# Row maxima of two attention stages: half groups, another lead, and the split of the rows on GpSimd

**Profile.** The page is one execution under the profiler, slowest core; times in us unless marked ns, Lnnn a source line. Parts: engine busy times, 40 slices in busy tenths (PEclk is TensorE's granted clock), DMA queues, the critical chain, the costliest instruction groups (busy, mean ns, idle before and its releaser), DMA issues. The chain is left out here.

```text
span 2800.1 us, 37219 instructions
## 1 busy us (share of the span) xinstructions
PE 2122.3 (76%) x13727; PEld 783.9 (28%) x13727; DVE 2019.7 (72%) x3286; ACT 1532.7 (55%) x2156; POOL 439.8 (16%) x353
## 2 busy tenths in 40 slices
PE   5478888887988483666666666664799999999984
PEld 2233333332433383222222122121122222222212
DVE  3478888863564252795895895994899999999933
ACT  4336666664455262553544554553077777777784
POOL 0100000000000345262261361361000000000000
PEclk8679999998999686898898898897599999999996
DMA  4531111113000021001001001002001010111003
GB/s 126 141 117 45 42 57 45 42 37 101 1 0 0 25 63 48 1 0 45 0 0 45 0 0 45 0 0 62 28 25 38 26 38 27 37 32 36 26 18 92
DMA packets 101101, 105.76 MB, mean 38 GB/s; under 512 B 28408, under 2 KB 72792, under 8 KB 100576
## 3 DMA queue, kind: packets, MB, share of 16 engines
q1 hardware_dynamic: 98880, 99.27, 12.1%
q0 software_dynamic: 2048, 4.20, 0.5%
HBM read 49.25 MB, written 52.56 MB: 36 GB/s over the span
## 5 line engine op out<-in xcount | busy, mean ns | idle before, releaser
L556 DVE TENSOR_REDUCE m_cat<-ps 128x1 f32<-128x512 f32 (+3 forms) x1824 | 1037.1, 628 | 118.6 <-PE ps L435 49.9
L528 ACT ACTIVATE work<-ps 128x1024 f32<-128x1024 f32 (+3 forms) x896 | 786.5, 932 | 438.4 <-PE ps L466 262.8
L435 PE MATMUL ps<-work 50*128 50x512 bf16 (+3 forms) x1792 | 538.5, 380 | 165.6 <-DVE m_cat L556 80.9
L497 PE MATMUL ps<-work 128*32 128x512 f32 (+3 forms) x3584 | 441.4, 565 | 0.9 <-ACT work L528 0.5
L1648 POOL TENSOR_TENSOR work<-work 128x1024 f32<-128x1024 f32 x128 | 301.2, 2353 | 427.4 <-DVE work L1601 412.7
L435 PEld LDWEIGHTS ps<-work 50*128 50x128 bf16 x1792 | 138.8, 93 | 694.9 <-DVE m_cat L556 575.3
L1601 DVE TENSOR_TENSOR_SCAN work<-ps,work 128x512 f32<-128x512 f32 x256 | 315.5, 1251 | 18.6 <-ACT ps L1503 4.3
L466 PE MATMUL ps<-work 53*128 53x512 bf16 (+3 forms) x1792 | 297.3, 360 | 15.7 <-ACT work L528 8.7
L1420 PE MATMUL ps<-work,w_ident 128*128 128x512 f32 x512 | 254.7, 620 | 71.3 <-POOL work L1648 71.0
L1503 ACT ACTIVATE ps<-work,a_neg 128x512 f32<-128x512 f32 x256 | 176.5, 693 | 94.6 <-DVE work L1601 85.4
L1413 PE MATMUL ps<-bc_parts,w_bc_sel 96*128 96x512 bf16 x256 | 82.6, 406 | 130.7 <-ACT work L1509 66.3
(11 more groups left out here) (255 smaller groups left out, 2314.3 us busy)
## 6 DMA issues: line engine op xcount, KB each, us to landing
scratch_o<-work SPq DMA_DIRECT2D x64, 256.0 KB, 2.1
work<-scratch_k SPq DMA_DIRECT2D x128, 100.0 KB
work<-scratch_q SPq DMA_DIRECT2D x128, 100.0 KB
scratch_q<-work SPq DMA_DIRECT2D x96, 128.0 KB, 2.4
scratch_k<-work SPq DMA_DIRECT2D x96, 128.0 KB, 2.4
w_W<-in_W SPq DMA_DIRECT2D x2, 2048.0 KB
work<-scratch_o SPq DMA_DIRECT2D x16, 256.0 KB, 4.8
v_tok<-scratch_o SPq DMA_DIRECT2D x16, 256.0 KB, 5.4
```

What stands on the lines that cost most here:

```text
L435: mm = nc.tensor.matmul(dst[:, 0:width], q_cols(p, 2 * pr + par, qt * P, P)[rows, :], KP[p][rows, pr, half * CH:half * CH + width], start= ...
L497: mm = nc.tensor.matmul(OB[32 * j:32 * j + 32, off:CH], VP[p][:, kc, j, :], src, start=(kc == 0), stop=(kc == lastk[qh]))
L528: nc.scalar.activation(EB[slot_at[n]][pr][:, :, off:CH], SB[pr][:, :, off:CH], ACT.Exp, scale=SCALE).then_inc(sems["exp_done"], 1)
L556: nc.vector.tensor_reduce(dst, SA[(2 * i + par) % 3][:, 0:width], AX.X, ALU.max).then_inc(sems["scores1_read"], 1)
```

**Old kernel.**

| | before |
|---|---|
| median of 3 runs | 2801.23 us |
| the profiled execution's own time | 2801.85 us |
| its span in the profile | 2800.1 us |
| TensorE busy | 2122.3 us (76%) |
| VectorE busy | 2019.7 us (72%) |
| ScalarE busy | 1532.7 us (55%) |
| GpSimd busy | 439.8 us (16%) |
| maxima, L556 (1824 VectorE instructions) | 1037.1 us |
| exponentials, L528 (896 ScalarE instructions) | 786.5 us |
| mean TensorE clock granted | 0.902 of full speed |

**Computes.**

```python
# first attention (causal), in block 1
scores = einsum('bhqd,bhkd->bhqk', q, k) / sqrt(HD)
scores = where(causal, -inf, scores)
attn = einsum('bhqk,bhkd->bhqd', softmax(scores), v)

# second attention (masked keys), in block 4
def masked_attn(tok_mask):
    key_mask = concatenate([ones((Bx, REG), bool), tok_mask], axis=1)
    l = where(key_mask[:, None, None, :], logits, -inf)
    return einsum('bhqk,bkhd->bqhd', softmax(l), v)
x_pos, x_neg = masked_attn(pos), masked_attn(~pos)
reg_out = (x_pos[:, :REG] + x_neg[:, :REG]) * 0.5
tok_out = where(pos[:, :, None, None], x_pos[:, REG:], x_neg[:, REG:])
```

**Change tried.** In the second attention a group's queries are two units of 512: maxima, rows and the waits for them go by unit. The query tile is laid out by halves for that, and its load writes two pieces per row. In the first attention the unit stays the whole group. The items run at a fixed distance ahead of the passes: 34 items in the first attention, 28 in the second. The turning of a unit's maxima stands behind the first item of the next unit, on TensorE and VectorE, and has a place of its own in the ring of banks. The four instructions of the split move from VectorE to GpSimd, and SyncE sends each part when it is there.

```diff
-        QW = GH * S + GH * XQ
+        QW = 2 * GH * (CH + XQ)
...
+            UNITS = 1 if causal else 2
+            s1, NI = [], []
+            for unit in range(UNITS):
+                for pr in range(2):
+                    for qt in range(unit * QT // UNITS, (unit + 1) * QT // UNITS):
...
-            LEAD = 10
+            LEAD = NP1 + 10 if causal else NI[0] + 11
             plan = [[] for _ in range(2 * NQ)]
-            items = [(1, i) for i in range(LEAD, NP1)] + [None, (1, NP1), None] + [(2, i) for i in range(LEAD)]
-            for n, item in enumerate(items):
-                if item:
-                    plan[n * 2 * NQ // len(items)].append(item)
+            for n in range(NP1):
+                plan[n * 2 * NQ // NP1].append(divmod(LEAD + n, NP1))
+
+            RING = NU + UNITS
+            TURN = 2
...
-            def sp_rows(sp, gi, p):
-                sp.wait_ge(sems["m_split"], gi + 1)
+            def sp_rows(sp, gi, p, unit):
+                v = UNITS * gi + unit
                 for t in range(3):
+                    sp.wait_ge(sems["m_part"], 3 * v + t + 1)
                     for r in (HR + t, RT + HR + t):
-                        sp.dma_start(QF[p][r:r + 1, 0:NM * P], m_parts[0:NM, p, t, :]).then_inc(m_rows[p], 16)
+                        dst = QF[p][r:r + 1, Q_HALF[unit]:Q_HALF[unit] + NM[unit] * P]
+                        sp.dma_start(dst, m_parts[0:NM[unit], v % 2, p, t, :]).then_inc(m_rows[unit][p], 16)
...
             def sp_step(sp, gi, p, rows, load):
+                if UNITS == 2:
+                    sp_rows(sp, gi, p, 1)
                 for o in range(NO - 1):
                     sp_store(sp, gi, o)
                 if rows:
-                    sp_rows(sp, gi + 1, (p + 1) % NB)
+                    sp_rows(sp, gi + 1, (p + 1) % NB, 0)
...
+            def pe_turn(pe, gi, unit):
+
+                at = turn_at(gi, unit)
+                bank_free(pe, at)
+                pe.wait_ge(sems["m_ready"], UNITS * gi + unit + 1)
+                nc.tensor.transpose(SA[at % 3][:, 0:P], m_col[:, :], w["ident"][:, :]).then_inc(sems["m_turned"], 1)
...
+                unit, at = part_of(i)
+                if at == 1 and gi + unit > 0:
+                    pe_turn(pe, *before(gi, unit))
...
             def pe_scores(pe, gi, p, k, n):
-                if n == 0:
-                    pe.wait_ge(m_rows[p], k * MROWS)
                 qh, kc, off, diag = s2[n]
+                if kc == 0 and qh < UNITS:
+                    pe.wait_ge(m_rows[qh][p], k * MROWS)
...
+                if at == 0 and v > 0:
+                    dve_turned(dve, *before(gi, unit))
+                if at == NI[unit] - 1:
+                    dve.wait_ge(sems["scores1_read"], gi * NU + 2 * i + 2)
+                    nc.vector.tensor_tensor(m_col[:, 0:NM[unit]], m_cat[:, v % 2, 0, 0:NM[unit]],
+                                            m_cat[:, v % 2, 1, 0:NM[unit]], ALU.max).then_inc(sems["m_ready"], 1)
+
+            def dve_turned(dve, gi, unit):
+                v = UNITS * gi + unit
+                dve.wait_ge(sems["m_turned"], v + 1)
+                nc.vector.tensor_scalar(m_neg[:, v % 2, 0, :], SA[turn_at(gi, unit) % 3][0:40, 0:P], -1.0, None,
+                                        ALU.mult).then_inc(sems["m_read"], 1)
+
+            def pool_split(pool, gi, p, unit):
+
+                v = UNITS * gi + unit
+                neg, rest = (m_neg[:, v % 2, i, :] for i in range(2))
+                parts = [m_parts[:, v % 2, p, t, :] for t in range(3)]
+                pool.wait_ge(sems["m_read"], v + 1)
+                nc.gpsimd.tensor_copy(parts[0], neg).then_inc(sems["m_part"], 1)
+                pool.wait_ge(sems["m_part"], 3 * v + 1)
+                nc.gpsimd.tensor_tensor(rest, neg, parts[0], ALU.subtract).then_inc(sems["m_chain"], 1)
+                pool.wait_ge(sems["m_chain"], v + 1)
+                nc.gpsimd.tensor_copy(parts[1], rest).then_inc(sems["m_part"], 1)
+                pool.wait_ge(sems["m_part"], 3 * v + 2)
+                nc.gpsimd.tensor_tensor(parts[2], rest, parts[1], ALU.subtract).then_inc(sems["m_part"], 1)
...
                 def _(pe):
-                    for i in range(NP1 + 1):
-                        t["pe_max"](pe, 0, 0, 1, i)
                     for i in range(LEAD):
-                        t["pe_max"](pe, 1, 1, 1, i)
+                        t["pe_max"](pe, i // NP1, i // NP1, 1, i % NP1)
...
-                    for g in range(NB, GROUPS):
-                        pool.wait_ge(sems["pv_done"], (g - NB + 1) * NQ)
-                        pool_v(pool, g, g % NB)
+                    for g in range(GROUPS):
+                        t["pool_split"](pool, g, g % NB, 0)
+                        if 0 < g <= GROUPS - NB:
+                            pool.wait_ge(sems["pv_done"], g * NQ)
+                            pool_v(pool, g + NB - 1, (g - 1) % NB)
+                        if t["UNITS"] == 2:
+                            t["pool_split"](pool, g, g % NB, 1)
```

More of the change, by code:

```diff
@@ L125, in build @@
         bc_parts = sb("bc_parts", [6 * DS, S], BF16)
-        m_cat = sb("m_cat", [P, 2, 40])
+        m_cat = sb("m_cat", [P, 2, 2, 40])
         m_col = sb("m_col", [P, P])
-        m_neg = sb("m_neg", [40, 2, P])
-        m_parts = sb("m_parts", [40, 3, 3, P], BF16)
+        m_neg = sb("m_neg", [40, 2, 2, P])
+        m_parts = sb("m_parts", [40, 2, 3, 3, P], BF16)
         small = sb("small", [P, 2, 160])
@@ L283, in build, with q_cols, q_halves @@
         assert 2 * S * 7 >= NB * QW
-        def q_cols(p, j, at, n):
-            return QF[p][:, j * S + at:j * S + at + n]
         def x_cols(p, j):
-            return QF[p][:, GH * S + j * XQ:GH * S + (j + 1) * XQ]
+            return QF[p][:, GH * CH + j * XQ:GH * CH + (j + 1) * XQ]
         def attention(tag, causal):
             NX = 0 if causal else 1
[L297 to L305, removed]
+            Q_HALF = (0, GH * CH + NX * GH * XQ)
+            def q_cols(p, j, at, n):
+                at = Q_HALF[at // CH] + j * CH + at % CH
+                return QF[p][:, at:at + n]
+            def q_halves(p, j):
+                return QF[p][:, 0:2 * Q_HALF[1]].rearrange("p (h n) -> p h n", h=2)[:, :, j * CH:(j + 1) * CH]
+            UNITS = 1 if causal else 2
[3 more added lines that the diff above has]
+                    for qt in range(unit * QT // UNITS, (unit + 1) * QT // UNITS):
+                        for half in range(2):
+                            width = min(CH, P * (qt + 1) - CH * half) if causal else CH
+                            if width > 0:
+                                s1.append((pr, qt, half, width, causal and width == P * (qt + 1) - CH * half))
+                if NX and unit == 0:
+                    s1.append(("x", None, None, CH, False))
+                NI.append(len(s1) - sum(NI))
             NP1 = len(s1)
@@ L328, in attention @@
             NEX = ex_at[-1] + 2
-            assert len(regular) % 2 == 0 and NU % 3 == 0
+            assert len(regular) % 2 == 0
             def after_scores(n, pr):
@@ L343, in after_values, with part_of, before, bank_at @@
                 return regular[k] + 1 - (NQ if k < 0 else 0)
-            LEAD = 10
+            LEAD = NP1 + 10 if causal else NI[0] + 11
             plan = [[] for _ in range(2 * NQ)]
-            items = [(1, i) for i in range(LEAD, NP1)] + [None, (1, NP1), None] + [(2, i) for i in range(LEAD)]
-            for n, item in enumerate(items):
-                if item:
-                    plan[n * 2 * NQ // len(items)].append(item)
+            for n in range(NP1):
+                plan[n * 2 * NQ // NP1].append(divmod(LEAD + n, NP1))
+            RING = NU + UNITS
+            TURN = 2
+            def part_of(i):
+                return (0, i) if i < NI[0] else (1, i - NI[0])
+            def before(gi, unit):
+                return (gi, unit - 1) if unit else (gi - 1, UNITS - 1)
+            def bank_at(g, i, par):
+                unit, at = part_of(i)
+                return g * RING + unit * (2 * NI[0] + 1) + 2 * at + par + (1 if at else 0)
+            def turn_at(g, unit):
+                return g * RING + 2 * NI[0] + 1 + TURN if unit + 1 < UNITS else (g + 1) * RING + TURN
+            def bank_free(pe, at):
+                if at < 3:
+                    return
+                g, r = divmod(at - 3, RING)
+                unit, r = (0, r) if r < 2 * NI[0] + 1 else (1, r - 2 * NI[0] - 1)
+                if r == TURN:
+                    if g + unit > 0:
+                        pe.wait_ge(sems["m_read"], UNITS * g + unit)
+                else:
+                    pe.wait_ge(sems["scores1_read"], g * NU + unit * 2 * NI[0] + (r + 1 if r < TURN else r))
             sems = {k: sem(f"{tag}_{k}") for k in (
-                "scores1", "x_half", "scores1_read", "m_ready", "m_turned", "m_chain", "m_split",
+                "scores1", "x_half", "scores1_read", "m_ready", "m_turned", "m_read", "m_chain", "m_part",
```

(61 more changed lines are left out.)

**Effect.** The edit saved 1.8% of the run time.

The changed kernel takes 2749.12 us (median of 4 runs, 2747.37 to 2750.39) against 2800.98 us of the kernel before on the same chip. The ratio is 0.9818, with a 95% interval from 0.9801 to 0.9835: about 52 us faster. The span of the profiled execution fell from 2800.1 to 2745.6 us.

The account below looks back on a forecast made before the run. VectorE was taken to bound the second attention, with no engine full in the first. From 2801 us, 44 (of 47 counted for the second attention's period and end) and 19 for the first came off: 2738 us, range 2715 to 2772.

Parts of the forecast that it names:

- VectorE bounds the second attention: Second attention: VectorE is the bound, busy 96 us of 100, against TensorE 92 and ScalarE 75.
- 42.0 us per group, 33 us in all: Second attention: with the transpose read without a wait, the period falls 2.2 us from 44.2; 33 us over 15 groups.
- A shorter lead pays behind the last maximum, 14 us: End of second attention: 15 passes instead of 23 behind the last maximum, 8 fewer at 1.8 us, about 14 us saved.
- 19 us in the first attention: First attention: some 2 us less on VectorE returns 1 to 1.5 us of TensorE idling per group; 16 groups, about 19 us.
- The rows should about fit, with little to spare: First attention: GpSimd's four smaller instructions and the row transfers about fit the some 7 us between transpose and scores.
- The way to the slower side: Both attentions: late rows stall TensorE 3 us at 48 hand-overs, costing 144 us against 63 gained, near 2882 us; slower 0.07.

**Why the prediction was right, and where its sum was not.**

The forecast was 2738 us, in a range of 2715 to 2772; 2749.12 us was measured. It summed three gains, 63 us: 33 from a shorter period in the second attention, 11 more (of 14) from a nearer end of it, 19 from the first attention. The two stages gave 52.5 us in the trace. Terms used below: an item is two score matmuls whose maxima VectorE takes, a half pass is one of the places over which a group's items are spread, the lead is the number of items that run ahead of the passes, and the row chain combines, turns and splits a unit's maxima.

**The main cause.** The row chain no longer stops the two engines that share the ring of banks: the split left VectorE, and the transpose stands behind the next unit's first item, so that neither engine waits for the transpose in the steady groups and no empty places are needed around it. That took 24.0 us from the first attention (525.8 to 501.7) and, in a run with whole groups and 43 items ahead as before and the rest as changed, 23.3 us from the second (771.2 to 747.9). Half groups and their shorter lead add only 5.2 us to the second attention's 28.5. How much of the 23.3 us is the split's and how much the deferred transpose's, no run separates; in half groups the split's place was worth 26.0 us.

**"VectorE bounds the second attention": right.** It is busy 95 to 96 us of 100 in both kernels, and 26.0 us came back there when the split was put back on VectorE.

**"42.0 us per group, 33 us in all": the step that failed.** The period fell from 44.32 to 43.58 us, 0.74 instead of 2.2, so about 11 us over 15 groups. The step was to count instructions and to say that the transpose, read an item later, is read without a wait. The read itself has no wait; the wait moved behind it. The transpose takes one of three banks, the next pair needs both banks of the pair before, and VectorE, signalled per pair, idles 0.29 us, twice per group. The one half pass in 34 without an item costs 0.53 us, and the pair that closes the first unit still 0.46, which the sum had left out although it was 0.49 us before. 42.0 + 0.58 + 0.53 + 0.46 = 43.57 us. With each matmul of an item signalling by itself, the period fell to 43.08 and the kernel to 2736.89 us: the pauses behind the reads were mostly the signal's, not TensorE's limit. Half groups also double the chain: in whole groups with the rest of the change the period was 42.82 us.

**"A shorter lead pays behind the last maximum, 14 us": right.** From the last maximum to the last copy's end the time went from 43.2 to 26.6 us (2681.2 to 2724.4 before, 2644.9 to 2671.5 after), 16.6 less. With 43 items ahead again, all else as changed, the kernel took 2767.00 us and the second attention 16.8 us more. The first exponential came 20 us sooner after the stage's start (51.7 against 72.1 us); that is the same gain seen from the other end, not a second one, as VectorE's work is the same in any order: with 43 items ahead its last maximum stood 718.0 us after the stage's start, with 28 ahead 716.7.

**"19 us in the first attention": near in size by luck, wrong in cause.** The forecast took it from relief of VectorE. With the split back on VectorE this stage lost only 3.0 us of 24.0, within what it varies between traces of the same code (3.8 us). What relief there was went for the most part into waits for rows, 4.5 us against 0.2. What matters is the order, and its two parts paid only together in these runs:

| first attention, us | empty places | one item in each half pass |
|---|---|---|
| transpose right behind the group's last item, split on VectorE | 525.8 (before) | 537.1 |
| transpose behind the next group's first item, split on VectorE | not run | 504.7 |
| transpose behind the next group's first item, split on GpSimd | 540.6 | 501.7 (after) |

The empty places, three of 27 that were kept free of items around the row chain, hid the wait of the chain: without them TensorE idled 1.70 us before each transpose, and in 12 of 13 groups the granted clock then fell to 0.50 to 0.59. The one group without that fall had a period of 29.55 us, against about 30.95 in the others and 29.94 before: by it, the clock is what made the even order alone slower, and without the fall it would have gained a little, though far less than with the deferred transpose (28.4 us with the split on VectorE too). Deferring the transpose takes that wait away, and then the empty places are bare loss: VectorE idled 2.56 us in them. The table's empty cell leaves open how much of 540.6 would go with the split on VectorE; some of it stands in a few long groups with late rows, where the clock fell too.

**"The rows should about fit, with little to spare": right, but not free.** In the first attention TensorE waited 4.5 us for rows between 200 and 560 us, 0.2 with the split on VectorE, and one such wait, 1.37 us at 507.03 us, had the clock at 0.50 behind it; in the second, no wait for rows is on the list between 2200 and 2600 us. The way to the slower side, 3 us of stall at each of 48 hand-overs, did not come.

**What to carry to other kernels.**

When a small dependent chain crosses two engines that also share a ring of buffers, place its middle step behind the next independent item on both engines, and only then close the gaps that were left for it; each alone made this kernel's first attention slower, closing the gaps by 11 us (through a clock that fell behind the new pause) and the deferred transpose, with the split on GpSimd as well, by 15 us. A chain that borrows a buffer of the ring can cost a pause behind it as well, here 0.29 us: look at what the next item must wait for, and signal the parts of an item singly where the reader can begin with the first (12 us here). Where VectorE was saturated, a shorter lead shortened only the tail behind its last instruction, so price it there, and set against it what makes it possible: here 16.8 us for the lead and 11.6 us for the second chain.

**What the hardware showed that was not expected.**

- With one item in each half pass and the transpose not deferred, TensorE paused 1.70 us once per group, and behind 12 of 13 such pauses the clock fell from 2.4 GHz to its lower level of 1.2 GHz: the granted clock was 0.50 to 0.59 in windows of 2 us there, and eight value matmuls took up to 1.94 us instead of 1.06. Behind the thirteenth pause, as long, the clock stayed at 1.00; why, no run shows. Over 200 to 300 us the mean was 0.95; in the kernel before it was 1.00, with TensorE about as busy (88.5 against 89.7 us of 100) and no such pause.
- GpSimd needs 287 ns for the 40x128 cast and 422 ns for the 40x128 subtraction, VectorE 219 and 284: 1.3 and 1.5 times. The Trainium skill's page "GPSIMD Engine Reference", section "Engine selection", has two-input operations about twice as slow as on VectorE and one-input ones near its rate; at this small size the rows show neither. The whole split took 1.64 us on GpSimd (388.09 to 389.73) against 1.10 on VectorE, and nothing waited for it in the second attention.
